# VectorE writes the normalised rows zc ahead of the index copy, the rotary products of q and the value gating

**Profile.** The page is one execution under the profiler, slowest core; times in us unless marked ns, Lnnn a source line. Parts: engine busy times, 40 slices in busy tenths (PEclk is TensorE's granted clock), DMA queues, the critical chain, the costliest instruction groups (busy, mean ns, idle before and its releaser), DMA issues.

```text
span 2531.8 us, 57965 instructions
## 1 busy us (share of the span) xinstructions
PE 2353.8 (93%) x17012; PEld 2170.2 (86%) x17013; DVE 1736.1 (69%) x4372; ACT 1111.6 (44%) x2462; POOL 1396.2 (55%) x1500
## 2 busy tenths in 40 slices
PE   7899999999999999999999999999999999999955
PEld 6799989898888888998889898898888898899944
DVE  7766677666776677766786667866677666776643
ACT  3444454344444354344444345344454344444423
POOL 5322233556656565556656557555665556555557
PEclk9999999999999999999999999999999999999965
DMA  5311112333333323333333323333323333233346
GB/s 167 107 59 54 58 53 69 77 81 89 72 84 84 79 78 83 76 85 85 74 81 90 78 80 85 78 81 86 89 67 87 81 80 86 63 73 73 69 86 114
DMA packets 181113, 205.08 MB, mean 81 GB/s; under 512 B 18665, under 2 KB 158185, under 8 KB 180945
## 3 DMA queue, kind: packets, MB, share of 16 engines
q1 hardware_dynamic: 101392, 104.66, 14.8%
q0 software_dynamic: 36672, 50.09, 11.9%
q10 hardware_dynamic: 42880, 48.25, 5.5%
HBM read 124.67 MB, written 78.27 MB: 80 GB/s over the span
## 4 chain that ended last, share of the span: by engine, by line
PE 50%; DVE 17%; issue 15%; DMA 9%; POOL 5%; ACT 2%; DVEq 1%; POOLq 0%; ACTq 0%; SPq 0%
PE S L1408 22%; PE O L1501 15%; DMA out_rows<-zd,perm 7%; PE W L1487 5%; PE M L1408 3%; DVE zc L936 2%; POOL out_rows L552 2%; PE M L1416 2%; DVE ptl L1009 2%; DMA out_rows<-v_stage,perm_all 2%; DVE r L966 2%; DVE zd L1198 1%; POOL zd L542 1%; PE S L1559 1%; PE S L1581 1%
## 5 line engine op out<-in xcount | busy, mean ns | idle before, releaser
L1501 PE MATMUL O<-vh,pth 128*128 128x256 f32 x2048 | 585.6, 286 | 0.8 <-DVE ptl L1009 0.8
L1501 PE MATMUL O<-vh,ptl 128*128 128x256 f32 x2048 | 576.6, 282 | 0.0
L1501 PE MATMUL O<-vl,pth 128*128 128x256 f32 x2048 | 575.2, 281 | 0.0
L714 ACT ACTIVATE pth<-W 128x512 fp32r<-128x512 f32 x512 | 287.1, 597 | 625.3 <-DVE zc L936 327.7
L1009 DVE TENSOR_TENSOR ptl<-W,pth 128x512 fp32r<-128x512 f32 x512 | 334.9, 683 | 196.3 <-ACT pth L714 196.3
L998 DVE TENSOR_REDUCE bank_max<-S 128x1 f32<-128x512 f32 x512 | 346.5, 685 | 145.1 <-PE S L1408 141.3
L1408 PE MATMUL S<-kh,qh 128*128 128x512 f32 x1024 | 425.1, 415 | 4.2 <-POOL ql L491 3.0
L706 ACT ACTIVATE prob<-S,neg_max 128x512 f32<-128x512 f32 x512 | 344.8, 687 | 158.8 <-DVE neg_max L1004 147.0
L1408 PE MATMUL S<-kl,qh 128*128 128x512 f32 x1024 | 406.3, 397 | 0.0
L1408 PE MATMUL S<-kh,ql 128*128 128x512 f32 x1024 | 405.9, 396 | 0.0
L1501 PEld LDWEIGHTS O<-vh,pth 128*128 128x128 f32 x2048 | 386.1, 189 | 8.2 <-DVE ptl L1009 2.0
(11 more groups left out here) (259 smaller groups left out, 4884.1 us busy)
## 6 DMA issues: line engine op xcount, KB each, us to landing
zd<-in_expert_b SPq DMA_DIRECT2D x162, 128.0 KB, 3.0
q_in<-q_rotated SPq DMA_DIRECT2D x64, 256.0 KB
x<-in_x SPq DMA_DIRECT2D x64, 256.0 KB, 3.1
out_rows<-x ACTq DMA_DIRECT2D x64, 256.0 KB
z_rows<-zc ACTq DMA_DIRECT2D x64, 256.0 KB
xa<-in_x SPq DMA_DIRECT2D x61, 256.0 KB
q_rotated<-q_rot ACTq DMA_DIRECT2D x56, 256.0 KB, 5.5
cs<-cos_table SPq DMA_DIRECT2D x61, 128.0 KB, 3.7
```

The lines of the kernel that those rows point to most:

```text
L714: act.activation(pth[:, k % 2, :], W[k % 2][:, :], ACT.Copy).then_inc(p_high, 1)
L1501: last = pe.matmul(O[:, 0:DIM], l_[:, k % 2, js], r_[:, t, :], start=(k == 0 and j == 0 and l_ is pth and r_ is vh), stop=(k == KB - 1 and ...
```

**Old kernel.**

| | before |
|---|---|
| median of 3 runs | 2532.16 us (2528.92 to 2532.39) |
| span of the profiled execution | 2531.8 us |
| PE busy | 2353.8 us (93%) |
| DVE busy | 1736.1 us (69%) |
| POOL busy | 1396.2 us (55%) |
| ACT busy | 1111.6 us (44%) |
| chain that ended last | PE 50%, DVE 17%, issue 15%, DMA 9%, POOL 5% |

**Computes.**

```python
h = _layernorm(x) * (1 + ca) + sa
x = x + ga * attention(h)            # rotary q and k, softmax(q k / sqrt(256)) v, then wo
h = _layernorm(x) * (1 + cb) + sb
x = x + gb * ffn(h)                  # a router picks one of 8 experts for each row:
                                     # relu(h w1 + b1) w2 + b2, argmax; then h @ expert_W[e] + expert_b[e]
```

**Change tried.** The call `apply_c` moves up in VectorE's list. It makes the 256 normalised rows `zc` in two instructions. It now stands directly behind the two low parts of the probabilities, ahead of the index copy (`rows`), the rotary products of q (`trig_q`) and the gating of v (`gate_v`). Nothing else is changed.

```diff
                 if g.B:
                     prob_low(g.n, 0, 0)
                     prob_low(g.n, 0, 1)
+                if g.C:
+                    apply_c(g.nC)
                 if g.D:
                     rows(g)
                 if g.A:
                     trig_q(g.nA)
                     gate_v(g.nA, g.i, g.bA)
-                if g.C:
-                    apply_c(g.nC)
                 if g.B and g.first:
                     split_v(g.b, 2)
                     split_v(g.b, 3)
```

**Effect.** The edit saved 1.6% of the run time.

| | before | after |
|---|---|---|
| median | 2532.27 us (2528.92 to 2534.59, 4 runs) | 2492.57 us (2488.45 to 2494.02, 4 runs) |
| span of the profiled execution | 2531.8 us | 2492.2 us |
| PE busy | 2353.8 us (93%) | 2350.8 us (94%) |
| DVE busy | 1736.1 us (69%) | 1741.9 us (70%) |
| POOL busy | 1396.2 us (55%) | 1402.7 us (56%) |

The ratio is 0.9843, with a 95% interval of 0.9831 to 0.9854: the kernel is 40 us faster. No engine's busy time changed by more than 12 us, and PE's fell by 3 us. What changed is waiting.

What follows compares the result with a forecast made beforehand. The prediction took PE, busy for 93% of the span, to bound the kernel. 33 us kept over 44 steps plus 2 us for slow stretches made about 35 us, so 2497 us, between 2478 and 2518 us.

Steps and rivals of the forecast that it cites:

- TensorE's waits for zc go: Before the transposes in the main loop: nearly all of PE's 62.2 us of waits for `zc`, 44 times, leaves this wait.
- zc is ready about 4 us sooner: In the step at 645 us, `zc` would be ready about 4 us sooner and PE's 2.21 us wait goes.
- Index copy and products start hardly later: On VectorE: no later where idle time is over 1.25 us, up to 0.5 us later where shorter; gating too.
- A longer gain than the 1.07 us by which hxl was ready ahead of TensorE turns into a wait for hxl: Step at 1330 us: `hxl` has 1.07 us of slack before PE takes it; a longer gain becomes a new wait.
- 0.75 us kept in each of 44 steps, 33 us: Main loop: of the gain at PE's waits for `zc`, 0.75 us stays in each of 44 steps, 33 us.
- 2 us for slow stretches of TensorE: Stretches like the one at 655 us, where four transposes behind the stall took 1.11 us: an estimated 2 us saved.
- The way to be slower: `zc` delays products and gathers 0.5 us, `hxl` holds PE: 0.3 us in 54 steps, 16 us, 2548 us; slower: chance 0.05.

**Why the prediction was right in direction and cause, and where its terms were off.**

**The cause.** The change saved 40 us (2532.27 to 2492.57 us) because TensorE no longer waits for `zc`. VectorE had made `zc` behind an index copy that stood idle until the scatter-adds had landed. Over the stretch from the tenth to the fifty-sixth step, the main loop, those waits went from 62.2 us to none, and that stretch got 40.7 us shorter, the rest of the kernel 1 us longer. Part of the gain came back as a new wait of 25.2 us, for `hxl`, the low part that the router needs.

**TensorE's waits for zc go.** Right. The prediction had them at 62 us, and all went.

**zc is ready about 4 us sooner.** This step failed in size. `zc` needs the scale `rstdC`, which GpSimd makes behind the issues of the scatter-adds, and the prediction did not look for it. VectorE waits for it 0.80 us in the step at 830 us, and `zc` took 1.47 us there where it had taken 1.24. In a mid-sequence step `zc` was ready 4.8 us behind the end of `rstdC` before the change and 1.6 us behind it after, so 3.2 us sooner. (For the step at 645 us the stall that the prediction read, from 649.24 us, would even have given 4.8 us; it came to 3.0 us.) It cost nothing: `zc` still lay ready 1.5 us before TensorE came to it.

**Index copy and products start hardly later.** Right. The index copy starts 1.5 us behind `rstdC` in a mid-sequence step, before and after.

**A longer gain than the 1.07 us by which hxl was ready ahead of TensorE turns into a wait for hxl.** Right, and nearly to the digit: the mid-sequence step fell by 1.05 us, from 37.25 to 36.20 us, and `hxl` is now ready only 0.06 us ahead. `hxl` hangs on the rotary products of q and on three gathers, which no step of the change brings forward. Four runs carry this. With `zc` behind the index copy but ahead of the products, the wait for `zc` was gone too (1.3 us), but the products were 0.7 us late, the wait for `hxl` grew to 49.3 us, and the kernel took 2524.83 us, with most of the gain lost. With `zc` ahead of the gating of v alone, behind the rotary products, the wait for `hxl` stayed at 0.5 us, and the kernel took 2502.32 us. And with `hxl` made ahead of the gathers in all steps but two of a sequence, the main loop was 14.0 us shorter than with the change alone, but made to the kernel before, the same move left it 0.8 us longer.

**0.75 us kept in each of 44 steps, 33 us.** This term was sized too small. Waits for `zc` less waits for `hxl` fell by 37.0 us in the main loop, 0.84 us in each of 44 steps. The prediction had taken 0.75 us, less than the slack of 1.07 us that it had read, while the mid-sequence steps gave 1.05 us.

**2 us for slow stretches of TensorE.** Also small: TensorE's busy time in the main loop fell by 3.8 us for the same work. The profile before has four stretches of 3.4 us at half clock there, and the profile after none. With the idle time, which fell by 36.9 us, this is the whole 40.7 us. The stretches are not fixed to the waits for `zc`: the clock fell at 655 and 1000 us about waits of 2.21 and 2.15 us for `zc`, at 952 and 1860 us behind waits of 2.28 and 1.81 us for `prob`, and stayed at full speed behind a wait of 2.92 us in the kernel after. Six other orders of the same operations, measured beside these two, had between one and eight such stretches in one profile each; the eight, two of them 6.8 us long, belong to the change with `hxl` ahead of the gathers in every step, in which TensorE stood for up to 4.2 us at a time. Whether the change removes them or one profile happened to have none is not settled; no run was made for it.

**The way to be slower.** The prediction named `zc` holding back the products, so that `hxl` comes late, at 2548 us. That mechanism exists: it is what ate the gain with `zc` behind the index copy. In the change it did not come, because `zc` runs there in time in which the index copy would have waited: the index copy starts as soon behind `rstdC` as before.

**What to carry to other kernels.**

When an instruction stands idle for a transfer, look at what is queued behind it that does not need the transfer, and move that ahead; here it was worth 1.6% with no work removed. Before summing up the waits, follow the other consumers of the same event to where the bottleneck engine meets them: the distance there is the cap on the gain of each step. And a move that pays in the ordinary step must be read in the first, second and last step of the loop too: making `hxl` ahead of the gathers saved 0.4 us in a mid-sequence step and yet made the kernel 16 us slower, through a store that waits for a gather once in each sequence, a late `ql` in each last step, and a last sequence whose short steps met the late gathers.

**What the runs showed of the hardware.**

The same two instructions, 128x256 float32 out of and into SBUF, took very different times by what GpSimd did beside them. From the tile view of `zc` between 500 and 2100 us: the kernel before (GpSimd works on the rotated q), after (on the rotated k), and with `zc` behind the index copy (GpSimd idle). The columns are min, median and max in ns of one instruction.

```profile
L936 DVE TENSOR_SCALAR zc<-x,mvC,rstdC x86: 499/665/822, 502.4 to 2095.2; 128x256 f32<-128x256 f32 x86
```

```profile
L936 DVE TENSOR_SCALAR zc<-x,mvC,rstdC x87: 401/810/993, 499.9 to 2092.1; 128x256 f32<-128x256 f32 x87
```

```profile
L936 DVE TENSOR_SCALAR zc<-x,mvC,rstdC x84: 405/412/417, 536.2 to 2083.5; 128x256 f32<-128x256 f32 x84
```

Beside an idle GpSimd an instruction took 412 ns, nearly without spread; beside its elementwise work the medians are 1.6 and 2.0 times that. The same shows within one kernel: in the kernel after, the 35 of these instructions in the whole trace that had no GpSimd instruction beside them took 399 to 414 ns, and of the 92 beside the rotated k all but one took 616 to 993 ns. In the kernel with `zc` behind the index copy the two took 0.74 us and not 1.24 us, so the rotary products started 0.7 us later, and not the 1.2 us that I had expected. The Trainium skill, GPSIMD Engine Reference, section Key points, says that GpSimd shares its SBUF interfaces with VectorE, with contention for instructions of VectorE that have two SBUF inputs or run in a 2-port mode. The traces agree if this instruction, which has one tensor input, runs in such a mode; the mode itself can't be read from a trace.
